# Main attention: the weighing put between the two score products of each half step, the opening loaded head by head, and the reciprocals spread by transfers

**Profiler page.** The page is one execution under the profiler, slowest core; times in us unless marked ns, Lnnn a source line. Parts: engine busy times, 40 slices in busy tenths (PEclk is TensorE's granted clock), DMA queues, the critical chain, the costliest instruction groups (busy, mean ns, idle before and its releaser), DMA issues. The chain is left out here.

```text
span 3558.4 us, 44702 instructions
## 1 busy us (share of the span) xinstructions
PE 2956.0 (83%) x14760; PEld 1666.4 (47%) x14761; DVE 2357.1 (66%) x3837; ACT 1392.3 (39%) x1627; POOL 775.0 (22%) x495
## 2 busy tenths in 40 slices
PE   7814899547999976999799799896999999999986
PEld 4513688547999962222232232222444444444443
DVE  5558566465766745777667667672787787777673
ACT  1100333123555521455455445463344444433331
POOL 2300455313444431011011011000221121122110
PEclk9955899858999986899999999997999999999998
DMA  3110344532332223330330430301011011011011
GB/s 123 58 45 0 83 109 92 106 127 72 78 63 61 58 49 53 67 58 15 63 58 8 71 58 8 59 8 48 13 34 46 10 46 46 13 51 57 7 46 60
DMA packets 121860, 189.33 MB, mean 53 GB/s; under 512 B 35453, under 2 KB 85650, under 8 KB 115280
## 3 DMA queue, kind: packets, MB, share of 16 engines
q1 hardware_dynamic: 94960, 152.80, 16.9%
q0 software_dynamic: 26752, 34.64, 6.1%
HBM read 124.65 MB, written 61.08 MB: 52 GB/s over the span
## 5 line engine op out<-in xcount | busy, mean ns | idle before, releaser
L2036 DVE TENSOR_REDUCE main_neg_max_half<-main_test 128x1 f32<-128x512 f32 x1024 | 652.5, 686 | 234.4 <-PE main_test L1859 227.4
L1966 ACT ACTIVATE main_probs<-main_score 128x1024 f32<-128x1024 f32 x512 | 501.3, 1023 | 441.8 <-PE main_score L1874 441.3
L1859 PE MATMUL main_test<-main_k_stack,main_q_stack 96*128 96x512 bf16 x1024 | 387.6, 411 | 119.7 <-DVE main_neg_max_half L2036 79.2
L2565 ACT ACTIVATE packed_probs<-packed_score 128x1024 f32<-128x1024 f32 x256 | 262.6, 1026 | 397.2 <-PE packed_score L2445 394.1
L2684 DVE TENSOR_REDUCE packed_neg_max_half<-packed_test 128x1 f32<-128x512 f32 x512 | 332.8, 686 | 94.9 <-PE packed_test L2426 91.0
L1859 PEld LDWEIGHTS main_test<-main_k_stack,main_q_stack 96*128 96x128 bf16 x1024 | 86.2, 98 | 529.3 <-DVE main_neg_max_half L2036 473.0
L1874 PE MATMUL main_score<-main_q_stack,main_k_stack 98*128 98x512 bf16 x1024 | 313.4, 390 | 19.8 <-ACT main_mod L1950 6.0
L1886 PE MATMUL main_acc<-main_probs,main_v 128*32 128x512 f32 x2048 | 278.9, 617 | 4.7 <-DVE main_context L2028 4.4
L2457 PE MATMUL packed_acc<-packed_probs,packed_v 128*64 128x512 f32 x1024 | 262.7, 620 | 0.0
L2426 PE MATMUL packed_test<-packed_k_a,packed_q_a 128*128 128x512 f32 x512 | 208.3, 449 | 56.6 <-DVE packed_neg_max_half L2684 46.5
L2629 POOL TENSOR_TENSOR packed_q_a<-packed_raw_q,packed_q_a 64x1024 fp32r<-64x1024 f32 x32 | 76.4, 2389 | 661.6 <-DVE packed_k_a L2681 616.2
(11 more groups left out here) (401 smaller groups left out, 6178.3 us busy)
## 6 DMA issues: line engine op xcount, KB each, us to landing
keep_ffn_w_raw<-in_l_w SPq DMA_DIRECT2D x16, 1024.0 KB, 6.4
keep_ffn_w_raw<-in_l_w SPq DMA_DIRECT2D x24, 512.0 KB, 4.4
main_q_stack<-scratch_q_parts SPq DMA_DIRECT2D x48, 256.0 KB, 9.4
main_k_stack<-scratch_k_parts SPq DMA_DIRECT2D x48, 256.0 KB, 18.7
packed_rden<-scratch_rden SPq DMA_DIRECT2D x32, 256.0 KB, 3.6
scratch_q_parts<-main_parts SPq DMA_DIRECT2D x8, 768.0 KB, 3.8
scratch_k_parts<-main_parts SPq DMA_DIRECT2D x8, 768.0 KB, 5.8
scratch_xn<-linattn_xn SPq DMA_DIRECT2D x4, 1024.0 KB, 6.6
```

Of the source, the lines that this page charges most:

```text
L1859: pe.matmul(take_test()[:, :], q_stack[0:STACK, h, t * P:(t + 1) * P], k_stack[0:STACK, h, chunk_at(chunk)], start=True, stop=True).then_i ...
L1966: act.activation(probs[t % 2][j][:, :], take_unit()[:, :], ACT.Exp).then_inc(unit_used, 1)
L2036: dve.tensor_reduce(neg_max_half[:, x // QC, x % QC:x % QC + 1], take_test()[:, :], AX.X, ALU.max, negate=True).then_inc(test_used, 1)
L2565: act.activation(probs[h % 2][t % RING][:, :], take_unit()[:, :], ACT.Exp).then_inc(unit_used, 1)
```

**Timings so far.**

| | before |
|---|---|
| time, median of 3 runs | 3563.53 us (3563.14 to 3566.5) |
| profiled execution, its own time | 3560.13 us |
| its span | 3558.4 us |
| granted TensorE clock, mean | 0.906 |
| TensorE busy in the span | 2956.0 us, 83% |
| VectorE | 2357.1 us, 66% |
| ScalarE | 1392.3 us, 39% |
| GpSimd | 775.0 us, 22% |
| row maxima of main attention, VectorE | 1024 of 686 ns: 652.5 us busy |
| exponentials of main attention, ScalarE | 512 of 1023 ns: 501.3 us busy |

**Reference program.**

```python
q = (hidden_states @ Wq + bq).reshape(b, s, NH, HD).transpose(0, 2, 1, 3)
k = (hidden_states @ Wk + bk).reshape(b, s, NH, HD).transpose(0, 2, 1, 3)
v = (hidden_states @ Wv + bv).reshape(b, s, NH, HD).transpose(0, 2, 1, 3)
scores = jnp.einsum('bhqd,bhkd->bhqk', q, k) / jnp.sqrt(jnp.asarray(HD, q.dtype))
mod = jax.nn.sigmoid(hidden_states @ cg_W + cg_b + (cons_vec @ am_W + am_b))
scores = scores * mod.transpose(0, 2, 1)[..., None]
probs = jax.nn.softmax(scores, axis=-1)
ctx = jnp.einsum('bhqk,bhkd->bhqd', probs, v).transpose(0, 2, 1, 3).reshape(b, s, h)
...
ctx = ctx * (1.0 - CAUSAL_W) + causal_ctx * CAUSAL_W
```

**Modification.** Of its three parts the first is one line: in each half step the order is now scores, test, weigh, test, scores, test, test. The second is in the opening of the stage: the small constants and each weight matrix have semaphores of their own, and the first stacks come in three sets (head 0; heads 1 to 3; heads 4 to 7), each of 12 transfers. The third is the way of the denominators: SyncE takes them between the loads of the q stack and of the k stack of a half, four transfers write each head's reciprocals to its 16 partitions, and VectorE multiplies once over 1024 columns from SBUF, without TensorE. The parts of q and k are also stored, and the next xT loaded, at other places in SyncE's order.

```diff
+FIRST_HEADS = (0, 1), (1, GROUP)
...
-    HALF_STEP = "scores", "test", "scores", "test", "weigh", "test", "test"
+    HALF_STEP = "scores", "test", "weigh", "test", "scores", "test", "test"
...
-        self.tail_tests = QC
-        self.turn_tests = GROUPS * (GROUP * ST * QC + 1 + QC)
+        self.tail_tests = 0
+        self.turn_tests = GROUPS * (GROUP * ST * QC + 1)
...
-        if t == self.NORMAL_AT and not (first and g == 0):
-            tests += [("den", g - 1, chunk) for chunk in range(QC)]
...
-        weights_in = m.sem("weights_in")
+        small_in = m.sem("small_in")
+        weights_in = {n: m.sem(f"w{n}_in") for n in "zqkv"}
+        heads_in = [m.sem(f"heads_in{n}") for n in range(len(FIRST_HEADS))]
...
-                def load_stacks(b, c):
+                def load_heads(number, first, end):
 
                     for n, (name, tile) in enumerate((("q", q_stack), ("k", k_stack))):
-                        sp.wait_ge(parts_out[n], (b * DC + c + 1) * 16)
+                        wait(sp, parts_out[n], 16)
                         for r, product in enumerate(PRODUCTS):
-                            sp.dma_start(tile[r * HD:(r + 1) * HD, 8 * c:8 * c + 8, :], d[f"{name}_parts"][product[n], c, :, :].rearrange("(h j) t -> j h t", j=HD)).then_inc(stack_in[c], 16)
+                            sp.dma_start(tile[r * HD:(r + 1) * HD, first:end, :], d[f"{name}_parts"][product[n], 0, first * HD:end * HD, :].rearrange("(h j) t -> j h t", j=HD)).then_inc(number, 16)
+
+                def load_stack(n, b, c):
+
+                    name, tile = (("q", q_stack), ("k", k_stack))[n]
+                    sp.wait_ge(parts_out[n], (b * DC + c + 1) * 16)
+                    for r, product in enumerate(PRODUCTS):
+                        sp.dma_start(tile[r * HD:(r + 1) * HD, 8 * c:8 * c + 8, :], d[f"{name}_parts"][product[n], c, :, :].rearrange("(h j) t -> j h t", j=HD)).then_inc(stack_in[c], 16)
...
-                def spread_denominators(turn):
+                def take_denominators(turn):
 
                     sp.wait_ge(context_ready, turn + 1)
                     sp.dma_start(d["den"], context[HD:P:32, :]).then_inc(den_out, 16)
                     sp.wait_ge(den_out, turn * 16 + 16)
                     sp.dma_start(den[:, :], d["den"].rearrange("j (r n) -> (j r) n", n=GROUP * SEQ // P)).then_inc(den_in, 16)
+
+                def spread_denominators(turn):
+
                     sp.wait_ge(rden_ready, turn + 1)
                     sp.dma_start(d["rden"].rearrange("j (r n) -> (j r) n", n=GROUP * SEQ // P), den[:, :]).then_inc(rden_out, 16)
                     sp.wait_ge(rden_out, turn * 16 + 16)
                     wait(sp, result_ready, turn)
-                    sp.dma_start(rden[HD:P:32, :], d["rden"]).then_inc(rden_in, 16)
+                    for j in range(GROUP):
+                        sp.dma_start(rden[32 * j:32 * j + HD, :], d["rden"][j, :].partition_broadcast(HD)).then_inc(rden_in, 16)
...
                 def turn(b, first, last):
-                    sp.wait_ge(unit_used, plan.units_before(b))
-                    if not last:
-                        load_xT(b + 1)
-                    store_parts(b, 1)
-                    load_stacks(b, 1)
                     for g in range(GROUPS):
-                        if g == 2 and not last:
+                        if g == 0:
+                            if first:
+                                store_parts(b, 1)
+                            sp.wait_ge(unit_used, plan.units_before(b))
+                            sp.nop(nofuse=True)
+                            stacks = b, 1
+                        elif g == 2 and not last:
                             store_parts(b + 1, 0)
                             sp.wait_ge(unit_used, plan.scored(b, 2 * ST - 1, last))
                             sp.nop(nofuse=True)
-                            load_stacks(b + 1, 0)
+                            stacks = b + 1, 0
+                        else:
+                            stacks = None
+                        if stacks:
+                            load_stack(0, *stacks)
+                        if not (first and g == 0):
+                            take_denominators(b * GROUPS + g - 1)
+                        if stacks:
+                            load_stack(1, *stacks)
                         if not (first and g == 0):
                             spread_denominators(b * GROUPS + g - 1)
+                        if g == 0 and not last:
+                            load_xT(b + 1)
                         if not (last and g + 1 == GROUPS):
                             maxima_rows((g + 1) % GROUPS, b * GROUPS + g + 1)
                         if g > 0:
                             store_result(b, g - 1)
                         elif not first:
                             store_result(b - 1, GROUPS - 1)
+                    if not last:
+                        store_parts(b + 1, 1)
 
                 load_xT(0)
-                for n in "zqkv":
-                    sp.dma_start(w[n][:, :, :], halves(d[f"l1_w{n}"])).then_inc(weights_in, 16)
-                for n in "zqk":
-                    sp.dma_start(bias[n][:, :], d[f"l1_bias_{n}"]).then_inc(weights_in, 16)
-                for dst, src in ((bias_v, "l1_bias_v"), (am_b, "l1_am_b"), (am_w, "l1_am_w"), (cons, "l1_cons"), (pick, "c_pick")):
-                    sp.dma_start(dst[:, :], d[src]).then_inc(weights_in, 16)
+                sp.dma_start(w["z"][:, :, :], halves(d["l1_wz"])).then_inc(weights_in["z"], 16)
+                for dst, src in ((am_w, "l1_am_w"), (cons, "l1_cons"), (am_b, "l1_am_b"), (bias["z"], "l1_bias_z"), (bias["q"], "l1_bias_q")):
+                    sp.dma_start(dst[:, :], d[src]).then_inc(small_in, 16)
+                sp.dma_start(w["q"][:, :, :], halves(d["l1_wq"])).then_inc(weights_in["q"], 16)
+                for dst, src in ((bias["k"], "l1_bias_k"), (bias_v, "l1_bias_v")):
+                    sp.dma_start(dst[:, :], d[src]).then_inc(small_in, 16)
+                for n in "kv":
+                    sp.dma_start(w[n][:, :, :], halves(d[f"l1_w{n}"])).then_inc(weights_in[n], 16)
                 sp.wait_ge(one_row, 1)
                 rows = slice(STACK, STACK + MAX_PARTS)
                 sp.dma_start(k_stack[rows, 1:, :], k_stack[rows, 0:1, :].to_broadcast([MAX_PARTS, HEADS - 1, SEQ])).then_inc(ones_in, 16)
                 store_parts(0, 0)
-                load_stacks(0, 0)
+                for number, (first, end) in zip(heads_in, FIRST_HEADS):
+                    load_heads(number, first, end)
+                load_heads(stack_in[0], GROUP, 2 * GROUP)
                 maxima_rows(0, 0)
                 take_turns(sp, turn)
+                take_denominators(BATCH * GROUPS - 1)
...
-                    else:
-
-                        if x == 0:
-                            pe.wait_ge(rden_in, (b * GROUPS + g + 1) * 16)
-                        pe.matmul(take_test()[:, :], pick[:, :], rden[:, chunk_at(x)], start=True, stop=True).then_inc(test_done, 1)
...
-                pe.wait_ge(weights_in, 16 * N_WEIGHTS)
+                pe.wait_ge(small_in, 16 * N_SMALL)
                 for c in range(DC):
                     last = pe.matmul(test[0][:, c:c + 1], am_w[:, c * P:(c + 1) * P], cons[:, :], start=True, stop=True)
                 last.then_inc(bias_ready, 1)
-                pe.wait_ge(bias_ready, 2)
                 counts["unit"], counts["test"] = Count(0), Count(0)
                 pe.wait_ge(xT_in, 16)
-                for unit in plan.UNITS.values():
-                    project(*unit)
+                for n, half in plan.UNITS.values():
+                    pe.wait_ge(weights_in[n], 16)
+                    project(n, half)
+                pe.wait_ge(bias_ready, 2)
                 for x in plan.first_tests:
+                    for number, (first, _) in zip(heads_in, FIRST_HEADS):
+                        if x == ("max", 0, first * ST * QC):
+                            pe.wait_ge(number, 16 * STACK_DMAS)
+                    if x == ("max", 1, 0):
+                        pe.wait_ge(stack_in[0], 16 * STACK_DMAS)
...
+                def normalise(number, g):
+                    into = result[g % 2]
+                    dve.wait_ge(rden_in, (number + 1) * 16 * GROUP)
+                    wait(dve, result_out, (number - 1) * 16 * GROUP)
+                    dve.scalar_tensor_tensor(into[:, :], context[:, :], 1.0 - CAUSAL_W, rden[:, :], ALU.mult, ALU.mult)
+                    dve.drain()
+                    dve.tensor_scalar(into[:, :], into[:, :], bias_v[:, g:g + 1], None, ALU.add).then_inc(result_ready, 1)
...
+                        if t == plan.NORMAL_AT and has_before:
+                            normalise(before, (g - 1) % GROUPS)
```

More of the change, by code:

```diff
@@ L1660, in main_attention @@
         cons = m.sb("cons", [HEADS, 1])
-        pick = m.sb("pick", [P, P])
         proj = [m.sb(f"proj{n}", [P, SEQ]) for n in range(2)]
@@ L1710, in main_attention @@
```

(11 more changed lines are left out.)

**Forecast.** Neither engine alone was taken to bound main attention, but the loop of product, reduction and next product through two test tiles. Terms of minus 45, 12, 15 and 10 us sum to minus 82, giving 3481 us, range 3452 to 3510.

**After the run.** New time over old: 0.9778, so faster.

The changed kernel takes 3483.84 us (median of 4 runs, 3478.68 to 3487.53) against 3563.34 us for the kernel before on the same chip: a ratio of 0.9778, with a 95% interval of 0.9759 to 0.9797, so 79.5 us less. The profiled execution has a span of 3479.9 us, against 3558.4 us.

What follows compares the result with a forecast made beforehand.

Steps and rivals of the forecast that it cites:

- The denominators: Main attention turns: VectorE's 55.0 us idle at 8 of 16 reciprocals, behind twelve stack transfers, nearly all goes; minus 45 us.
- The first stacks: Stage opening: TensorE waits 21.90 us for the first k stack; head 0 alone lands sooner; minus 10 us.
- The wait of TensorE for the reciprocals: Main attention: TensorE waited 18.6 us for the reciprocals twice; VectorE now needs them at the same step; minus 12 us.
- The pick products: Half steps around them, 3.80 and 4.53 against 3.14 us: about 1 us saved per each of 16 groups; minus 15 us.
- The order of the half step: Main attention loop: same pieces in another rotation, the one wait as long; counted as nothing, plus or minus 5 us.
- The way to the other side: Late first loads and spreading transfers make VectorE wait at step 5, stopping tests; about 3575 us; slower overall given 0.04.

**Why the prediction was right, and where its terms were off.**

The prediction was 3481 us (3452 to 3510), and the kernel took 3483.84 us. Its main cause was right. That the sum came within 3 us is luck: of its five terms two were too small and two were nearly absent, and the errors cancelled.

The main cause of the measured gain is the order of transfers: the denominators of the softmax, which VectorE inverts, and the first heads of the q and k stacks no longer wait behind stack loads that nobody needs yet. The kernel before with SyncE's new order in the turns and the new opening, and nothing else of the change, takes 3481.59 us against 3567.56 us, 86 us less, ratio 0.9766; the whole change has a ratio of 0.9778. In what follows a group goes through steps 0 to 7: VectorE inverts the denominators in step 3 and multiplies by them in steps 5 and 6. A "test" is the score product whose row maxima VectorE takes, and "weighing" the product of the exponentials with v.

- **The denominators, forecast as minus 45 us.** VectorE sat idle for 55.0 us before eight reciprocals, and its tests, and with them TensorE, stopped. The cause was right, the size too small. Not all eight waits stood behind stack loads: six did, 47.7 us, and the other 7.2 us, in the last group and behind it, are still there (7.3 us). But step 3 of all groups fell by 57.0 us (156.0 to 99.0), and SyncE's order alone gave 51 us by the times. The forecast left out that a long stall also costs clock: the time at a granted TensorE clock of 1.2 instead of 2.4 GHz (low clock) fell in the turns from 65 us to 10 us with this order alone; how much of the 9 us beyond the idle time that is, was not measured. About half of the 57 us comes of taking the denominators ahead of the six loads of the k stack: with them behind these loads again, step 3 takes 29 us more, and the kernel 21 us more by the ratios. The other half goes, by the trace of one group, to the loads being issued earlier.
- **The first stacks, forecast as minus 10 us of a 21.90 us wait.** Too small. The argument was that the parts must still be split and stored first, but the wait began when that was done: the loads were issued from 1349.23 to 1355.87 us, and TensorE waited for their landing from 1356.7 to 1378.62 us. With head 0 first the wait is 0.24 us, and the heads behind it come in time, because VectorE needs 0.6 us or more for each of the 16 tests of a head. Loading in three sets alone gave 24 us by the medians and took 22.5 us from the opening; with the weights counted one by one as well, the opening is 25.3 us shorter.
- **The wait of TensorE for the reciprocals, forecast as minus 12 us of "18.6 us, twice".** This step failed. The profile's 18.6 us are one wait of less than 10 us, told once for TensorE's product (8.9 us) and once for its weight load (9.8 us), and it stands at the end of the stage, where the denominators of the last group make their way with nothing else left to do. The change leaves that chain in place: from the copy of the last acc to the next stage it is 18.6 us before and 17.1 us after, 1.5 us less.
- **The pick products (TensorE's spreading of the reciprocals over the partitions), forecast as minus 15 us.** This step failed too. In groups at full clock steps 5 and 6 did fall, from 15.7 to 14.9 us, close to the 1 us a group of the forecast. But VectorE now multiplies for 2.0 us in one piece, TensorE has no test to do meanwhile, and in seven of the thirteen groups that have all their tests the granted clock falls behind it (1.00, then 0.60 and 0.54), a weighing takes 1.94 instead of 1.06 us, and the two steps take 16.2 to 16.6 us. The sum over all groups is 239.3 us before and 239.0 us after. With pick products and multiplication as before, and the opening, SyncE's order and half-step order otherwise equal, none of the thirteen groups has low clock there; with the spreading by transfers eight have, and the kernel takes 3489.81 instead of 3481.59 us, a difference at the edge of what the times can tell. So it is the new spreading that costs the clock. Whether it is the missing products or the multiplication in one piece instead of two was not separated.
- **The order of the half step, forecast as nothing, plus or minus 5 us.** Right, and for the reason given: it is the old cycle rotated. Plain half steps stay at 3.14 to 3.15 us. It isn't neutral at the edges: a half step with the copy of the weighing's result takes 4.64 instead of 3.99 us, or 6.6 instead of 7.0 us where a projection stands in it, and the last group, which has no tests, 37.5 instead of 33.5 us, for a reason that was not isolated. With the old order put back in the changed kernel the time was 3489.81 us, ratio 0.9787 against 0.9778, no difference that can be told; in the two traces the turns are 5.7 us longer with the old order, 4.8 us of it in steps 5 and 6, where eight groups instead of seven lost clock.
- **The way to the other side** (transfers come late at step 5 and stop the tests there) didn't come: behind the k loads the store of the reciprocals takes 8.8 us to land, but in the group looked at they are sent on to their partitions at 1686.54 us, and VectorE multiplies by them at 1696.28 us without a wait. Its waits for them, 10.4 us in all, stand only in the last group and behind it.

By parts (denominators, wait for the reciprocals, pick products, first stacks, half-step order): forecast -45, -12, -15, -10, 0, sum -82; measured in the profiled executions -57.0, -1.5, -0.3, -25.3, and +1.6 for all else in the turns, sum -82.5, of which the rest of the program, unchanged, took back 4.0 us, for a reason that was not found.

**What to carry to other kernels.**

Here a small transfer landed only when the loads ahead of it in its issuer's order had landed: put it ahead of bulk that is needed later, and split the first bulk load by what the first consumer needs. Before a wait is counted, look at where it stands and on how many rows it is shown. And removing work from TensorE can take its clock down with it: count what the engine will do in the gap.

**What the hardware showed that was not expected.**

- Work that only fills a stall can pay for itself. With the pick products in place (two fp32 products in four records, 2.07 us of TensorE) steps 5 and 6 took 15.7 to 15.9 us in every one of the 13 groups that have all their tests, in the kernel before and in the three runs that kept them; without them, 14.9 to 15.0 us or 16.2 us and more, up to 18.9 us in the changed kernel with the old half-step order. Which groups are hit differs from kernel to kernel: 7 of 13 in the changed kernel, 8 with the old half-step order, 3 with the denominators behind all stack loads; and by the clock records each group that is hit has 3.4 us of low clock or more in these steps, and no other has any. What decides it in a single group was not found.
- A store of 16 KB landed in 1.9 us with no other transfers about, in 6.8 us behind six loads of 256 KB issued 7.9 us earlier, and in 20.5 and 22.0 us behind twelve. Behind the six it landed with the last of them: the load by 1671.4 us, the store by 1671.32 us.
